# A second exponential from PSUM to f16 for the high half of the attention probabilities

**Profiler page.** One profiled execution on the slowest core, in us unless ns is written; L12 is line 12 of the kernel. 1 busy time (PEld: TensorE's weight loads), 2 busy tenths in 40 slices (PEclk: granted clock), 3 DMA queues, 4 the chain that ended last, 5 costly groups with the idle time before them and its releaser, 6 DMA issues.

```text
span 1850.0 us, 30086 instructions
## 1 busy us (share of the span) xinstructions
PE 1627.1 (88%) x9608; PEld 915.0 (49%) x9609; DVE 1177.5 (64%) x2562; ACT 831.8 (45%) x1118; POOL 714.0 (39%) x614
## 2 busy tenths in 40 slices
PE   0899998995799998899999979999998999999887
PEld 0244443442345565554556545455555454556553
DVE  7787878874746557655575675556556564654664
ACT  2311111112555556445565554465555445555542
POOL 4002111112444456415354462544446344444642
PEclk7899999998799999999999999999998999999998
DMA  5000000000447788202796650177667104768721
GB/s 173 23 1 0 0 0 0 0 0 13 153 94 138 133 150 151 78 1 61 135 165 114 134 130 7 29 137 145 113 122 147 52 1 96 143 117 136 130 76 50
DMA packets 450852, 155.00 MB, mean 84 GB/s; under 512 B 423312, under 2 KB 434314, under 8 KB 450710
## 3 DMA queue, kind: packets, MB, share of 16 engines
q1 hardware_dynamic: 449746, 151.76, 40.8%
q10 hardware_dynamic: 964, 1.51, 0.3%
HBM read 43.18 MB, written 5.18 MB: 26 GB/s over the span
## 4 chain that ended last, share of the span: by engine, by line
PE 50%; issue 9%; DVE 6%; ACT 5%; DMA 2%; SPq 1%; POOL 1%; DVEq 0%; ACTq 0%; POOLq 0%
PE ps L1511 8%; PE ps L64 5%; PE psB L1491 5%; PE ps L66 5%; PE ps L65 5%; PE psA L64 3%; PE psA L65 3%; PE psA L66 3%; PE psB L64 2%; PE psB L66 2%; PE psB L65 2%; PE psA L1491 2%; ACT pr L1127 2%; PE ps L1525 1%; DVE oT L1311 1%
## 5 line engine op out<-in xcount | busy, mean ns | idle before, releaser
L1008 POOL TENSOR_TENSOR p<-pr,p 128x1280 f16<-128x1280 f32 x160 | 420.2, 2626 | 467.6 <-ACT p L1134 447.8
L393 DVE TENSOR_SCALAR oh_src<-iota,ids 128x1250 f16<-128x1250 f16 x352 | 191.4, 544 | 70.2 <-PE p_cnt L573 33.3
L573 PE MATMUL p_cnt<-oh_src,oh_dst 128*128 128x512 f16 (+1 forms) x1056 | 210.3, 343 | 27.4 <-DVE oh_dst L395 27.3
L1134 ACT ACTIVATE p<-pr 128x1280 f16<-128x1280 f32 x160 | 203.0, 1269 | 8.0 <-DMA pT<-p 0.2
L1511 PE MATMUL ps<-pT,v 128*128 128x256 f16 (+3 forms) x1600 | 190.2, 276 | 0.0
L1511 PEld LDWEIGHTS ps<-pT,v 128*128 128x128 f16 (+1 forms) x1600 | 159.7, 100 | 37.0 <-issue 4.4
L1289 DVE CUSTOM_DVE_ANT_0 psB<-psB,edges 128x1250 f32<-128x1250 f32 (+1 forms) x80 | 117.3, 1467 | 91.3 <-PE psB L1491 91.1
L1127 ACT ACTIVATE pr<-psA,small 128x1250 f32<-128x1250 f32 x80 | 104.1, 1302 | 152.1 <-DVE small L1289 152.1
L573 PEld LDWEIGHTS p_cnt<-oh_src,oh_dst 128*128 128x128 f16 x1056 | 86.9, 98 | 148.0 <-DVE oh_dst L395 87.8
L1127 ACT ACTIVATE pr<-psB,small 128x1250 f32<-128x1250 f32 (+1 forms) x80 | 103.9, 1299 | 99.4 <-DVE small L1289 99.4
L1289 DVE CUSTOM_DVE_ANT_0 psA<-psA,edges 128x1250 f32<-128x1250 f32 x80 | 116.9, 1461 | 45.0 <-PE psA L1491 44.6
(11 more groups left out here) (259 smaller groups left out, 3485.7 us busy)
## 6 DMA issues: line engine op xcount, KB each, us to landing
wstage<-in_m_w SPq DMA_DIRECT2D x16, 512.0 KB
pT<-p SPq DMA_TRANSPOSE x320, 3.5
wstage<-in_w_cond SPq DMA_DIRECT2D x8, 512.0 KB
pT<-in_wv SPq DMA_DIRECT2D x32, 128.0 KB, 2.4
pT<-in_wo SPq DMA_DIRECT2D x32, 128.0 KB, 2.6
wstage<-in_wq SPq DMA_DIRECT2D x6, 512.0 KB
wstage<-in_wk SPq DMA_DIRECT2D x6, 512.0 KB
x_scratch<-x SPq DMA_DIRECT2D x1, 2560.0 KB, 8.8
```

The costliest lines, as they stand in the source:

```text
L393: dve.tensor_scalar(oh_src[:, slot, :], iota[:], ids[:, 0, bass.ds(i * SLOTS + slot, 1)], None, ALU.is_equal)
L573: last = pe.matmul(p_cnt[:, a:b], oh_dst[:, slot, :], oh_src[:, slot, a:b], start=False, stop=False)
L1008: pool.tensor_tensor(p16[:, n % 2, 1, :], pr[:, n % 2, :], p16[:, n % 2, 0, :], ALU.subtract).then_inc(p16_lo, 1)
L1134: act.activation(p16[:, n % 2, 0, :], pr[:, n % 2, :], ACT.Copy).then_inc(p16_hi, 1)
```

**Timings so far.**

| quantity | value |
|---|---|
| median of three runs | 1850.7 us (1848.36 to 1853.66) |
| time of the profiled execution | 1851.82 us |
| its span | 1850.0 us |
| busy TensorE / VectorE / ScalarE / GpSimd | 88 / 64 / 45 / 39 % of the span |
| mean granted clock of TensorE | 0.97 |
| exponentials, 160 | 1.30 us each |
| copies to f16, 160 | 1.27 us each, 203.0 us in all |
| subtractions for the low half, 160 | 2.63 us each |

**Computes.**

```python
scores = einsum('ehd,ehd->eh', q[src], k[dst])
smax   = segment_max(scores, src)
ex     = exp(scores - smax[src])
denom  = segment_sum(ex, src)
out    = segment_sum((ex / denom[src])[:, :, None] * v[dst], src)
x      = x + out.reshape(N, D) @ wo + bo
```

**Change tried.** ScalarE runs the exponential twice per step from the same PSUM tile: first to f16, into the high half `p16`, without a row sum, then to f32 as before, with the row sum. The copy `rows_high`, which stood behind `oT`, goes. The wait for the transpose of two steps earlier, which stood at the copy, stands ahead of the first exponential. GpSimd's subtraction waits for both exponentials. The padding columns of `p16` are set to zero once at the start.

```diff
--- before.py
+++ after.py
@@ -992,6 +992,7 @@
             pool.memset(stage[:], 0.0).then_inc(pool_step, 1)
             pool.memset(ones[:], 0.0).then_inc(pool_step, 1)
             pool.memset(pr[:, :, N:NPAD], 0.0).then_inc(pool_step, 1)
+            pool.memset(p16[:, :, :, N:NPAD], 0.0).then_inc(setup, 1)
             pool.memset(small[:], 0.0).then_inc(pool_step, 1)
             pool.wait_ge(pool_step, 4)
             pool.memset(ones[0:1, :], WS).then_inc(pool_step, 1)
@@ -1005,6 +1006,7 @@
                 if n >= 2:
                     pool.wait_ge(turned_lo[(n - 2) % 4], free)
                 pool.wait_ge(p16_hi, count)
+                pool.wait_ge(exp_done, count)
                 pool.tensor_tensor(p16[:, n % 2, 1, :], pr[:, n % 2, :], p16[:, n % 2, 0, :], ALU.subtract).then_inc(p16_lo, 1)
 
             def inverse(i, before, aggregated, count, done):
@@ -1122,16 +1124,13 @@
             def exponential(b, n):
                 r = rows(n % NT)
                 if n >= 2:
+                    act.wait_ge(turned_hi[(n - 2) % 4], turns(b, n - 2))
                     act.wait_ge(p16_lo, b * STEPS + n - 1)
                 act.wait_ge(masked, b * STEPS + n + 1)
+                act.activation(p16[0:r, n % 2, 0, 0:N], scores_bank[n % 2][0:r, 0:N], ACT.Exp, bias=small[0:r, n % 8, 0:1],
+                               scale=-1.0).then_inc(p16_hi, 1)
                 act.activation(pr[0:r, n % 2, 0:N], scores_bank[n % 2][0:r, 0:N], ACT.Exp, bias=small[0:r, n % 8, 0:1], scale=-1.0,
                                accum_out=small[0:r, n % 8, 1:2]).then_inc(exp_done, 1)
-
-            def rows_high(b, n):
-                if n >= 2:
-                    act.wait_ge(turned_hi[(n - 2) % 4], turns(b, n - 2))
-                act.wait_ge(exp_done, b * STEPS + n + 1)
-                act.activation(p16[:, n % 2, 0, :], pr[:, n % 2, :], ACT.Copy).then_inc(p16_hi, 1)
 
             def values(b, n):
                 G = values_at(n - 1)
@@ -1155,8 +1154,6 @@
                     if n < STEPS:
                         exponential(b, n)
                     values(b, n)
-                    if n < STEPS:
-                        rows_high(b, n)
                     v_jobs(b, V_STEPS.get(n, ()))
                     if n - 1 in steps:
                         split(names[i], loads_before(b) + i)
```

**After the run.** The edit cost 4.6% of the run time.

| quantity | before | after |
|---|---|---|
| median time of four executions, us | 1850.66 (1848.36 to 1853.66) | 1936.91 (1934.65 to 1939.16) |
| profiled execution, us | 1851.82, span 1850.0 | 1939.16, span 1937.3 |

The ratio is 1.0465, with a 95% interval of 1.0445 to 1.0485: 86 us slower, where 72 us were forecast.

A forecast was written before the change was run, and what follows sets the result against it. The prediction took the attention steps to be bound by TensorE and the loop that stops it once per group, through oT, without slack. 60 groups times 1.2 us gave 72 us, so 1922 us, range 1896 to 1944.

The forecast's parts named there:

- ScalarE's work stays alike: On ScalarE, a copy of 1.27 us goes and an exponential of 1.30 us comes: close to neutral; busy only 45%.
- each of 60 groups is late by 1.2 us: In four attention blocks, 15 groups each wait for oT, which the new exponential ahead of it delays by about 1.2 us.
- Groups ahead of a change of head: Three of 18 steps that evict oT: projections fill TensorE for over 10 us and hide the delay.
- The sum of 60 times 1.2, or 72 us: Whole forecast loss in the attention steps: 60 groups waiting for oT, 1.2 us each, 72 us slower.
- starts hardly earlier: GpSimd's subtraction needs both exponentials, so it was forecast to start hardly earlier; nothing was given for this.
- an earlier f16 half gives nothing: The f16 half is ready about 1.5 us earlier, so transposes start earlier; no large TensorE wait shows this; nothing given.
- The rival: Earlier high-half transposes clear the DMA queue, TensorE's reordered idle time hides late oT: near 1846 us; no separate chance given.

**Why the time rose, and where the forecast fell short.**

**Main cause: shown.** The kernel became 86 us slower because the new exponential stands ahead of the eviction of `oT` in ScalarE's in-order stream, and that eviction is a link of the loop that sets TensorE's pace: TensorE's wait for the low half of `oT` rose from 47.9 to 113.6 us. The copy it replaced stood behind the eviction. With the f16 exponential and its wait for a transpose moved behind the eviction, and TensorE's guard of the PSUM area moved to that exponential, the kernel took 1847.67 us, the same as the kernel before. That wait was not the cause: the mask ended all 358.6 us that ScalarE idled ahead of the f16 exponentials in the changed kernel. With the old copy moved ahead of the eviction it took 1957.38 us without any second exponential. With the eviction ahead of both exponentials it took 1817.62 us. The kernel before took 1848.08 us beside these three.

**That ScalarE's work stays alike: held.** ScalarE was busy 831.8 us before and 828.4 us after. On the whole it was idle for more than half of the span; the cost came from one instruction's place.

**That each of 60 groups is late by 1.2 us: held in 42 of them.** There the period, from one `oT` to the next, grew by 1.09 to 1.24 us; in one undisturbed group it went from 8.50 to 9.70 us with TensorE's busy time unchanged at 7.96 us. Groups ahead of a change of head lost nothing, as forecast: the projections hid the delay.

**The sum of 60 times 1.2, or 72 us: too small.** From the start of one `oT` to the next, these 60 groups together grew by 91.7 us in the profiled executions (the first one counted from the start of the execution); the rest of the attention blocks gave 3.0 us back. The forecast's range, 1896 to 1944 us, held the measured time, but no term of its sum stood for the missing 20 us. They sit in a minority of groups, and two readings of the trace account for most of them. No run isolates either.

The first is VectorE's work on a weight half, which runs right behind the low half of `oT`. The forecast gave nothing for GpSimd, as its subtraction "starts hardly earlier". From the start of the step's first exponential that held: 2.97 us before (948.05 - 945.08), 2.76 us after (975.09 - 972.33). But the eviction moved back, and measured from it the subtraction starts earlier: 1.69 us behind it before (948.05 - 946.36), 0.28 us after (975.09 - 974.81). So it now overlaps VectorE's work. ScalarE's eviction, then VectorE, then GpSimd, before and then after:

```profile
946.36 0.37 ACT L1143 ACTIVATE oT<-ps 128x256 f16<-128x256 f32 x1
```

```profile
946.76 0.42 DVE L1311 SCALAR_TENSOR_TENSOR oT<-ps,oT 128x256 f16<-128x256 f32 x1 [0.91 <-ACT oT L1143]
947.21 1.22 DVE L1279 SCALAR_TENSOR_TENSOR wc<-wstage,wc 64x1024 f16<-64x1024 f32 x1
```

```profile
948.05 2.86 POOL L1008 TENSOR_TENSOR p<-pr,p 128x1280 f16<-128x1280 f32 x1 [2.38 <-ACT p L1134]
```

```profile
974.81 0.38 ACT L1142 ACTIVATE oT<-ps 128x256 f16<-128x256 f32 x1
```

```profile
975.22 0.42 DVE L1308 SCALAR_TENSOR_TENSOR oT<-ps,oT 128x256 f16<-128x256 f32 x1 [2.08 <-ACT oT L1142]
975.68 3.10 DVE L1276 SCALAR_TENSOR_TENSOR wc<-wstage,wc 64x1024 f16<-64x1024 f32 x1
978.81 1.47 DVE L1286 CUSTOM_DVE_ANT_0 psA<-psA,edges 128x1250 f32<-128x1250 f32 x1
```

```profile
975.09 2.61 POOL L1010 TENSOR_TENSOR p<-pr,p 128x1280 f16<-128x1280 f32 x1 [2.29 <-ACT pr L1132]
```

The same instruction takes 1.22 us where it starts ahead of GpSimd's and 3.10 us where it starts inside it, and the next mask (978.81) stands behind it. Seven groups with such a split at full clock grew by 0.8 to 1.6 us more than 1.2 each: four with this one, three with one of 128x1024 that went from 1.22 to 3.21 us. Not every such overlap costs time: in seven other groups a split that had started inside GpSimd's subtraction now starts clear of it and fell from some 2.4 to 1.22 us, and their periods grew by 1.2 us all the same. The Trainium skill states in "SBUF — State Buffer", section "Who interferes with whom", that a VectorE instruction with two SBUF inputs contends with a GpSimd instruction that reads SBUF. The trace agrees: the split reads two SBUF tiles and went from 1.22 to 3.10 us, while the low half of `oT`, with one input in PSUM, took 0.42 us both outside GpSimd's subtraction and inside it.

The second is TensorE's clock, of which the forecast said nothing. Windows after, of TensorE (stretch, us, busy, granted clock, DMA share, GB/s):

```profile
911.00:912.00 1.00, 0.96 (x6) 1.00 0.53 107
912.00:913.00 1.00, 0.00 (x0) 1.00 1.15 210
913.00:914.00 1.00, 0.00 (x0) 1.00 0.10 19
914.00:915.00 1.00, 0.77 (x5) 1.00 0.88 173
915.00:916.00 1.00, 1.00 (x10) 0.77 1.08 198
916.00:917.00 1.00, 1.00 (x6) 0.50 1.13 211
917.00:918.00 1.00, 1.00 (x7) 0.50 0.91 172
918.00:919.00 1.00, 1.00 (x6) 0.52 1.12 207
919.00:920.00 1.00, 1.00 (x7) 1.00 0.11 22
```

TensorE stood idle for 2.27 us while it waited for the late `oT`, and behind that the granted clock was 0.50, its lower level of 1.2 GHz, for about 3 us. Five groups with such a stretch, which before had none, grew by 1.7 us more than 1.2 each. In two of these five the clock shares it with a split of 32x512 that went from 0.77 to 2.56 us inside GpSimd's subtraction; a group with that split at full clock grew by 0.6 us more than 1.2. Over the four blocks the time at half clock rose from 27 to 55 us. Most groups waited and kept the clock: the period of 9.70 us ran at 1.00 throughout, and so did the first group of the first block, though TensorE stood idle there for the same 2.27 us. What decides between the two stays open.

**That an earlier f16 half gives nothing: not tested alone.** The f16 half is ready 1.5 us earlier after the mask, and the time still rose by more than the delay of `oT` explains; no run takes that earlier start away by itself.

**The rival, in which transposes clear the DMA queue sooner and TensorE's idle time shifts and hides the late `oT`: did not come.** TensorE works through its matmuls in program order, and its wait for the low half of `oT` rose by 65.7 us in the same 60 places. The time came below the kernel before only when `oT` was moved ahead of both exponentials: 1817.62 us.

**What to carry to other kernels.**

On an engine that works in order, an exchange of equal work is not neutral when it changes place: ask what stands behind the new instruction, and whether that is a link of the loop that sets the pace. The count of waits on that link times the time that the engine is held gives most of the price; then look at what now runs at the same time as what, since shifted work can slow other engines. If a link is small and its input is ready, try it ahead of the long instructions: here the order alone moved the same work between 1818 and 1937 us.

**What the runs showed of the hardware beyond that.**

- VectorE's weight split lasted 1.22 us or 3.10 us, by whether it started ahead of or inside GpSimd's subtraction; in the second case it ended 1.08 us behind that subtraction's end. GpSimd's own, started inside VectorE's, grew from 2.61 to 2.86 us.
- Behind an idle time of 2.27 us TensorE's granted clock was at 1.2 GHz for some 3 us, in a stretch where it was otherwise nearly always at work; after the same idle time in another block it stayed at 2.4 GHz.
- ScalarE started a second exponential 1.20 us after the first from the same PSUM tile, while a copy of what it had just written started only 0.28 us after the read of the row sum began: reading the result cost a wait that reading the source again did not. With the f16 exponential second, it started 0.09 us after that read began.
